# Two-layer adaptive-norm FFN on 8 cores: weight-block sums, low-rank transposes and convolution loads put in another order

**Trace summary.** How to read it: one execution, slowest core, us unless ns; L and a number is a source line. 1 busy time by engine, 2 the same in 40 slices (tenths; PEclk the granted TensorE clock), 3 DMA queues, 4 the chain that set the end, 5 groups by cost and what they waited for, 6 DMA issues and landing times.

```text
span 290.3 us, 5442 instructions; the slowest of 8 cores (287.9 to 290.3 us)
## 1 busy us (share of the span) xinstructions
PE 279.6 (96%) x1693; PEld 270.3 (93%) x1693; DVE 172.2 (59%) x445; ACT 74.0 (25%) x159; POOL 157.0 (54%) x209
## 2 busy tenths in 40 slices
PE   8999999999999999999999989978999998999985
PEld 7899999999999999999999979977999988999974
DVE  0599246848475665543658966597656155563543
ACT  2488421212211111124621042322011310123000
POOL 3099930655523643336249892446841696326970
PEclk9999999999999999999999999999999999999999
DMA  6999384651150407756850852982402896035003
GB/s 172 296 320 363 108 285 138 156 148 40 72 146 20 155 0 184 201 145 130 186 147 0 231 70 74 177 160 64 122 3 108 198 188 102 2 112 179 2 0 145
DMA packets 30907, 38.85 MB, mean 134 GB/s; under 512 B 10576, under 2 KB 21408, under 8 KB 30880
## 3 DMA queue, kind: packets, MB, share of 16 engines
q1 hardware_dynamic: 30560, 38.03, 49.2%
q10 hardware_dynamic: 320, 0.48, 0.5%
HBM read 30.11 MB, written 8.40 MB: 133 GB/s over the span
## 4 chain that ended last, share of the span: by engine, by line
PE 79%; DVE 9%; issue 4%; DMA 4%; SPq 1%; ACT 0%; DVEq 0%; ACTq 0%
PE psB L1281 30%; PE psB L1473 10%; PE psT L1260 9%; PE psB L1385 9%; PE psT L1244 4%; DMA conv_x<-x_scratch 4%; PE psB L1307 4%; PE psB L1463 4%; PE psT L1314 3%; PE psB L1499 3%; DVE stage L1086 2%; DVE Ylo L912 1%; DVE stage_r L1092 1%; DVE small L1045 1%; DVE small L1048 1%
## 5 line engine op out<-in xcount | busy, mean ns | idle before, releaser
L1281 PE MATMUL psB<-Whi,Yhi 128*128 128x384 f32 (+2 forms) x192 | 45.7, 346 | 0.0
L1281 PE MATMUL psB<-Whi,Ylo 128*128 128x384 f32 (+2 forms) x192 | 44.5, 340 | 0.0
L1281 PE MATMUL psB<-Wlo,Yhi 128*128 128x384 f32 (+2 forms) x192 | 44.5, 340 | 0.0
L502 POOL TENSOR_TENSOR Wlo<-stage,Whi 128x290 fp32r<-128x290 f32 (+1 forms) x28 | 30.4, 1122 | 14.3 <-DVE weighted_low L1062 9.1
L1281 PEld LDWEIGHTS psB<-Whi,Ylo 128*128 128x128 f32 x192 | 34.9, 189 | 0.0
L1281 PEld LDWEIGHTS psB<-Wlo,Yhi 128*128 128x128 f32 x192 | 34.8, 189 | 0.0
L1281 PEld LDWEIGHTS psB<-Whi,Yhi 128*128 128x128 f32 x192 | 34.1, 190 | 0.8
L515 POOL TENSOR_TENSOR res<-X,bias 128x256 f32<-128x256 f32 x28 | 19.7, 736 | 27.6 <-DVE outb L947 14.3
L1260 PE MATMUL psT<-taps,conv_x 128*128 128x128 f32 x256 | 31.2, 276 | 1.0 <-DMA conv_x<-x_scratch 1.0
L1260 PEld LDWEIGHTS psT<-taps,conv_x 128*128 128x128 f32 x256 | 30.6, 192 | 1.4 <-issue 1.3
L524 POOL TENSOR_TENSOR res<-res,bias 128x256 f32<-128x256 f32 x32 | 26.4, 859 | 2.1 <-DMA res<-x_scratch 2.1
(11 more groups left out here) (196 smaller groups left out, 570.9 us busy)
## 6 DMA issues: line engine op xcount, KB each, us to landing
stage<-in_l0w SPq DMA_DIRECT2D x8, 580.5 KB, 14.9
stage<-in_l1w SPq DMA_DIRECT2D x8, 580.0 KB, 8.2
x_scratch<-outb SPq DMA_DIRECT2D x8, 512.0 KB, 4.2
conv_x<-x_scratch SPq DMA_DIRECT2D x16, 256.0 KB, 6.4
res<-x_scratch SPq DMA_DIRECT2D x8, 512.0 KB, 6.0
conv_x<-x_scratch SPq DMA_DIRECT2D x16, 254.0 KB, 7.9
X<-in_x SPq DMA_DIRECT2D x7, 512.0 KB, 6.3
out<-outb SPq DMA_DIRECT2D x11, 256.0 KB, 2.2
```

Source lines behind the costliest of these rows:

```text
L502: last = pool.tensor_tensor(Wlo[:, k, piece], stage[:, k, piece], as_f32(Whi[:, k, piece]), ALU.subtract)
L1281: last = mm(psB[:, 3 * par + b, 0:cols], y, w[:, k, BANK0[b]:BANK0[b] + cols], start=(k == 0 and y is yh and w is Whi), stop=(k == KT - 1 ...
```

**Timings so far.**

| | before |
|---|---|
| time, median of 3 runs | 292.76 us (290.98 to 292.88) |
| the profiled execution: its time | 292.19 us |
| the profiled execution: span of the slowest core | 290.3 us (cores 287.9 to 290.3) |
| TensorE matmul busy | 279.6 us (96%) |
| VectorE busy | 172.2 us (59%) |
| ScalarE busy | 74.0 us (25%) |
| GpSimd busy | 157.0 us (54%) |
| granted TensorE clock by core | 0.991 to 0.999 |
| chain that ended last | PE 79%, DVE 9%, issue 4%, DMA 4% |

**Reference program.**

```python
def _L1_ffn_ref(x, gate_w, base_w, base_b, lora_A, lora_B):
    gate_logits = jnp.einsum('bsd,ed->bse', x, gate_w)
    weights, selected = jax.lax.top_k(gate_logits, K)
    weights = jax.nn.softmax(weights.astype(jnp.float32), axis=2).astype(x.dtype)
    result = jnp.einsum('bsd,od->bso', x, base_w) + base_b
    w_full = jnp.sum(jax.nn.one_hot(selected, E, dtype=x.dtype) * weights[..., None], axis=2)
    low = jnp.einsum('bsd,erd->ebsr', x, lora_A)
    lora_out = jnp.einsum('ebsr,eor,bse->bso', low, lora_B, w_full)
    result = result + SCALING * lora_out
    return result
...
    x = x + _L0_ffn_ref(_L0_cond_ref(x, cond_128, ...), ...)
    x = x + _L1_ffn_ref(_L1_cond_ref(x, cond_128, L1_cond_weight, L1_cond_c_weight, fside_S_0), ...)
    return x
```

**Modification.** On VectorE the fourth weight-block sum and the split of the second go ahead of the evacuation of tile 11's convolution. On TensorE `turn(9)`, `turn(n)` and `turn(n + 1)` each go behind one more product; VectorE's `low_ht(n + 1)` and ScalarE's `high_ht(n + 1)` move with them. On the DMA queue the convolution inputs of tiles 14 and 15, the third pair, are issued during the first pair, tile 14's ahead of its stores and tile 15's between them, instead of at the head of the second pair. No operation is added or dropped.

```diff
--- before.py
+++ after.py
@@ -450,16 +450,19 @@
             halves = slice(0, HB), slice(HB, H)
             for q in range(PAIRS):
                 n = FIRST + 2 * q
-                if q < PAIRS - 1:
+                if q == 0:
                     next_x(n, 1, 1)
                     next_x(n + 1, 1, 1)
-                if q == 0:
                     store(n - 1, 1)
                     load_res(n + 1)
+                if q < PAIRS - 2:
+                    next_x(n + 2, 1, 1)
                 sp.wait_ge(half_emitted, 4 * q + 1)
                 store_half(n, halves[0])
                 sp.wait_ge(half_emitted, 4 * q + 2)
                 store_half(n + 1, halves[0])
+                if q < PAIRS - 2:
+                    next_x(n + 3, 1, 1)
                 sp.wait_ge(half_emitted, 4 * q + 3)
                 store_half(n + 1, halves[1])
                 if q < PAIRS - 1:
@@ -842,9 +845,10 @@
                 high_y_sum(4, q)
                 high_ht(n, 1)
                 weigh(n + 1, 1)
+                if q < PAIRS - 1:
+                    split_y(n + 2, 1, range(2))
                 high_ht(n + 1, 1)
                 if q < PAIRS - 1:
-                    split_y(n + 2, 1, range(2))
                     split_y(n + 3, 1, range(2))
 
 
@@ -1151,10 +1155,11 @@
                         dve.wait_ge(t_raw, 2)
                         sum_w(2, w22, w_raw(1))
                     else:
+                        dve.wait_ge(t_raw, 3)
+                        sum_w(4, w21, w_raw(2))
+                        split_w_sum(2)
                         evacuate_conv(n + 2, 0)
                         evacuate_conv(n + 2, 1)
-                        dve.wait_ge(t_raw, 3)
-                        sum_w(4, w21, w_raw(2))
             run(dve, step)
 
             def emit_half(n, h, q, pieces=1):
@@ -1178,7 +1183,6 @@
                     split_y(n + 1, 1, range(2))
                     low_ht(n - 1, 1)
                     add_rest(n - 1)
-                    split_w_sum(2)
                     split_w_sum(4)
                 weigh(n, 1)
                 if q == 0:
@@ -1190,12 +1194,12 @@
                 dve.wait_ge(sum_product, 4 * q + 1)
                 dve.wait_ge(first_copied, q + 1)
                 nc.vector.tensor_tensor(u_sum, psB[:, 4, 0:SUMMED], v_sum, ALU.add).then_inc(u_ready, 1)
-                low_ht(n + 1, 1)
                 if more:
                     evacuate_conv(n + 2, 1)
                     split_y(n + 2, 1, range(1))
                 dve.wait_ge(sum_product, 4 * q + 2)
                 nc.vector.tensor_tensor(v_sum, psB[:, 4, 0:SUMMED], v_sum, ALU.add).then_inc(u_ready, 1)
+                low_ht(n + 1, 1)
                 if more:
                     split_y(n + 2, 1, range(1, 2))
                 add_rest(n)
@@ -1509,16 +1513,16 @@
                 else:
                     pe.wait_ge(emitted, n - 1)
                 product(0, y_block(n, 0), w_block(0, 0)).then_inc(first_product, 1)
+                narrow(n, range(KH, KT))
                 if q == 0:
                     turn(n - 1)
-                narrow(n, range(KH, KT))
                 pe.wait_ge(first_copied, q + 1)
                 product(0, y_block(n, 1), w_block(1, 0), start=False).then_inc(y_used, 1)
                 if q == 0:
                     up(n - 1, 1)
                 narrow(n + 1, range(KH))
+                narrow(n + 1, range(KH, KT))
                 turn(n)
-                narrow(n + 1, range(KH, KT))
                 if q:
                     pe.wait_ge(half_emitted, 4 * (q - 1) + 2)
                 else:
@@ -1531,7 +1535,6 @@
                     pe.wait_ge(half_emitted, 4 * (q - 1) + 3)
                 pe.wait_ge(s_lo, 4 * q + 1)
                 product(4, y_sums(2), w_sums(2)).then_inc(sum_product, 1)
-                turn(n + 1)
                 if more:
                     convolve(n + 2, 1)
                 pe.wait_ge(s_lo, 4 * q + 2)
@@ -1539,6 +1542,7 @@
                 if q == 0:
                     pe.wait_ge(t_lo_pool, 2)
                 product(4, y_sums(3), w_sums(3), start=False).then_inc(sum_product, 1)
+                turn(n + 1)
                 if more:
                     convolve(n + 3, 0)
                 if q:
```

**Predicted.** TensorE was taken to bound the kernel where the change acts, with only 4.9 us of idle holes from 180 us on to win. The terms -1.7 - 1.0 + 0.6 = -2.1 us gave 290.6 us, range 288.6 to 292.5 us.

**After the run.** The edit saved 1.1% of the run time.

| | before | after |
|---|---|---|
| time, median of 4 runs each | 292.08 us (290.98 to 292.88) | 288.69 us (288.66 to 288.99) |
| ratio, with its 95% interval | | 0.9889 (0.9848 to 0.9929) |
| the profiled execution: its time | 292.19 us | 288.99 us |
| its spans, eight cores | 287.9 to 290.3 us | 285.3 to 287.3 us |

The kernel became 3.4 us faster; the interval of the ratio reaches from 2.1 to 4.4 us. The 292.76 us given for the kernel before was the median of three runs; a fourth, beside the new kernel, brought it to 292.08 us.

The account below looks back on a forecast made before the run.

Parts of the forecast that it names:

- A saving over 1%: Whole kernel: faster by over 1%, chance 0.25, against 0.71 for within 1% and 0.04 for slower by over 1%.
- First pair: Transposes of tiles 9 and 10: holes of 1.74 and 1.06 us close, new copy wait about 1.2 us; -1.7 us.
- Second pair: Convolution inputs of tiles 14 and 15 issued some 8 to 14 us earlier: the DMA wait goes, -1.0 us.
- Last pair: Tile 15's gates start about 0.8 us late behind tile 14's later transpose; longer wait for the sum, +0.6 us.
- The feared delay of residual loads: Part of the strongest way to slower (294.0 us): convolution transfers between stores hold back residual loads by over 5 us.

**Why the prediction was right in most of its course and short in its size.**

The main cause of the gain is VectorE's part of the change, the fourth weight-block sum and the second block's split put ahead of tile 11's evacuation, where VectorE had been idle. With that part alone the kernel took 288.63 us, beside 291.68 us for the kernel before on the same chip and 288.69 us for the whole change (ratios to before of 0.9894 and 0.9889). It shortened the first pair's front, from tile 11's second group of convolution matmuls to tile 12's first, from 23.55 to 20.63 us (medians of the cores). VectorE in the kernel before, on its slowest core (start us, us, engine, line, operation, idle before it):

```profile
180.73 0.69 DVE L905 TENSOR_TENSOR mixbuf<-psT,row 128x512 f32<-128x512 f32 x1 [1.97 <-PE psT L1260]
184.09 0.69 DVE L905 TENSOR_TENSOR mixbuf<-psT,row 128x512 f32<-128x512 f32 x1 [2.67 <-PE psT L1260]
184.70 1.75 DVE L1086 TENSOR_TENSOR stage<-stage 128x1536 f32<-128x1536 f32 x1
186.36 0.29 DVE L1056 COPY low_gates<-psB 128x136 f32<-128x136 f32 x1
...
190.70 0.70 DVE L1062 TENSOR_TENSOR weighted_low<-low_gates,small 128x128 f32<-128x128 f32 x1 [0.24 <-DVE small L1048]
```

It sat idle for 1.97 and 2.67 us ahead of the two evacuations, then formed the sum, and only then began tile 9's gates (the chain from `low_gates` to `weighted_low`, for whose result the transpose waits), at 186.36 us, with the result at 191.40 us. In the kernel after, where tile 11's second group starts at the same time (182.03 us for 182.04), the gates begin at 185.68 us and the result is there at 190.00 us. Of these 1.4 us, 0.7 are the earlier start; the other 0.7 come from the chain itself, which ran 4.32 us for 5.04, and no run shows why.

The prediction gave 290.6 us, 2.1 us under before, with a range of 288.6 to 292.5 us; measured were 288.69 us, 3.4 us under before. That this lies inside the range, by 0.1 us, is partly luck. The forecast was counted from 292.76 us, 0.7 us above the median of four, and the saving was 1.3 us too small. A saving over 1% (1.1% was measured) had been given a chance of 0.25. Its terms, one by one:

- First pair, forecast -1.7 us, measured -1.9 us in that stretch on the profiled slowest core (23.39 to 21.50 us). The forecast let the later transpose of tile 9 cover its hole of 1.74 us at the price of a new wait for ScalarE's copy of the first product, 0.6 us won in all, and the moved split and the later transpose of tile 10 close that tile's hole of 1.06 us. The course in the trace was this one: no hole at either transpose, the product behind the copy 0.55 us earlier, and a wait of 1.40 us ahead of it, forecast at 1.2 us. The copy stands behind the split of the transposed rows in ScalarE's list, so it can't start before that transpose. By the Trainium skill, Perfetto Trace Analysis, section "Tensor Engine Instruction (MATMUL, LD_WEIGHTS)", ScalarE and VectorE are strict FIFOs; the trace agrees, with the copy starting 1.04 us after the transpose here (191.81 to 192.85 us) and 1.08 us after it with the transpose early (189.06 to 190.14 us).
- What failed in this step is what it credited. It gave VectorE's part of the change nothing at tile 9 and took the new wait as the price of covering the hole. But with the sums ahead, tile 9's weighted rows are ready at 190.00 us; with the sums alone the hole was down to 0.34 us, with every transpose in its old place. So the 12 matmuls ahead of the transpose cost more than they cover. With only that transpose put back the stretch took 20.59 us instead of 21.51 us, and the kernel 288.02 us, 0.7 us under the whole change. In this stretch the late transposes help only where the sums are late: alone they cut it to 22.37 us and took the kernel from 291.68 to 290.15 us.
- Second pair, forecast -1.0 us from issuing tile 14's and 15's convolution inputs earlier, measured -1.36 us on the slowest core (34.89 to 33.53 us from tile 12's first to tile 14's first convolution). The DMA wait of 1.0 us went, as forecast: tile 14's last input transfer, which landed 0.25 us ahead of that convolution before, landed 19 us ahead of it after. The other 0.35 us (0.25 to 0.35 on the cores that had no DMA wait) were missed: tile 12's transpose in the middle of the narrow product got its weighted rows at 234.47 us for a slot at about 234.5, so the stream of matmuls stretched around it without any wait being listed. The same happens at tile 14's transpose, in the same place of the last pair (the kernel before; start us, us):

```profile
269.38 0.34 PE L1463 MATMUL psB<-Whi,Ylo 128*128 128x392 f32 x1
269.57 0.30 PE L1294 MATMUL psB<-ident,weighted_low 128*128 128x128 f32 x1
269.81 0.42 PE L1463 MATMUL psB<-Whi,Yhi 128*128 128x392 f32 x1
270.06 0.34 PE L1463 MATMUL psB<-Wlo,Yhi 128*128 128x392 f32 x1
```

  From the matmul ahead of the transpose to the second behind it these are 0.68 us; in the kernel after, with the transpose ready long before its slot, the same step takes 0.47 us (268.19 to 268.66 us). So 0.21 us of the 0.35 are seen; where the rest comes from was not taken apart. The kernels with early transposes all have medians of 33.78 to 33.88 us there, those with late ones 33.53 to 33.55.
- Last pair, forecast +0.6 us because the later transpose of tile 14 would hold tile 15's gates back by 0.8 us; measured +0.08 us (34.92 to 35.00 us from tile 15's second convolution to the last matmul). This is the term that was mis-sized most. The gates of tile 15 did start later, by 0.65 us: 0.92 us after the product in front of them began instead of 0.27 (269.32 against 268.40, and 272.29 against 272.02 before). But the product behind the sum came 5.99 us after that start for 5.70 us, 0.29 us later and not 0.6, because the chain of gates ran 0.37 us shorter (4.45 us for 4.82, from its copy to the end of the weighted rows), and the stretching around tile 14's transpose, the 0.21 us told above, went: 0.29 - 0.21 = 0.08 us.

Worked out for the two profiled slowest cores: -1.9 - 1.36 + 0.08 = -3.2 us, against -3.4 us in the medians. A second reason for the size is the metric. On a core without a DMA wait the three stretches give -2.0 - 0.35 + 0.08 = -2.3 us, and the middle core of the timed executions fell by just that, from 288.95 to 286.6 us; the slowest core fell by 2.95 us, from 289.9 to 286.95. The DMA wait does not fall on all cores: in the profiled execution before, one core had 1.0 us of it, one 0.3 us, six none. Taking the early transfers out of the changed kernel left the middle core at 286.7 us (286.6 with them) and moved the slowest from 286.95 to 288.1 us, and the time from 288.69 to 289.81 us. In the kernel before the same transfers alone gave 0.6 us (291.68 to 291.12 us), and on top of the sums alone nothing that can be told (288.63 us with either order). So their worth lies between 0 and 1.1 us by which core is hit, and the intervals of these times are some 0.3% (0.9 us) to either side; it stays open how much of the 3.4 us is theirs.

The parts do not add. In the front of the first pair the sums alone gave 2.9 us, the transposes alone 1.2 us, both 2.0 us: two remedies for the same hole, of which the second takes back 0.9 us of the first.

The feared delay of residual loads did not appear: TensorE waited for no transfer, and GpSimd, which takes them in, waited 0.9 us for them from 180 us on, for 1.1 us before.

**What to carry to other kernels.**

When TensorE waits for a chain on another engine, first empty that engine's list ahead of the chain into its own idle time (here 1.97 and 2.67 us ahead of two evacuations took 3.5 us of sums); that shortens the wait, and cost nothing in any stretch here. Moving the waiting operation behind other work only hides the wait, and everything that stands behind its result in some engine's list (here a copy that a product needs) moves back with it: check each part again once the other is in. And on several cores a wait on a transfer that only one core has counts in the time when it makes that core the slowest (up to 1.1 us here), though the middle core shows nothing of it.

**What the runs showed of the hardware.**

TensorE's clock fell behind holes of 1.7 us. In the profiled execution before, six of the eight cores had a granted clock of 0.50, the lower of the two levels (1.2 of 2.4 GHz), for some 3.5 us, soon after the hole of 1.74 us at tile 9's transpose. Core 0 before (stretch, its length, busy us and count of TensorE matmuls, of weight loads, VectorE, ScalarE, GpSimd, granted clock, DMA share, GB/s):

```profile
190.00:191.00 1.00, 0.28 (x2) 0.21 (x2) 1.00 (x2) 0.00 (x0) 1.00 (x2) 1.00 0.06 19
191.00:192.00 1.00, 1.00 (x6) 0.99 (x6) 1.00 (x2) 0.89 (x3) 0.12 (x1) 0.77 0.28 84
192.00:193.00 1.00, 1.00 (x5) 1.00 (x4) 1.00 (x4) 0.80 (x2) 0.00 (x0) 0.50 1.13 270
...
194.00:195.00 1.00, 1.00 (x5) 1.00 (x4) 1.00 (x2) 0.00 (x0) 0.00 (x0) 0.53 1.19 211
195.00:196.00 1.00, 1.00 (x8) 1.00 (x7) 1.00 (x1) 0.00 (x0) 0.00 (x0) 1.00 1.19 214
```

The matmuls of that stretch took 0.53 us each instead of 0.34. Cores 3 and 6 had the same hole and kept 1.00. The length of the hole alone does not tell: behind the waits of 1.40 and 1.53 us of the changed kernel the clock stayed at 1.00 on all eight cores, while in the changed kernel with all transposes back one core lost it behind a hole of 1.19 us near the start, at 13.3 us, for some 7 us. That core ended 3.1 us behind the next. A stretch of it, in the same columns:

```profile
16.00:18.00 2.00, 2.00 (x8) 1.55 (x8) 1.47 (x4) 1.92 (x4) 1.71 (x3) 0.50 0.99 339
```

By the Trainium skill, TensorE: Matmul & The Clock Gate, section "What's actually happening", a gate passes half or all of the clock's pulses by how busy the array has been; the trace agrees with its two levels. At tile 9's transpose the fall cost little: the first pair's front took 23.54 to 23.58 us on the cores with it and 23.39 and 23.47 us on the two without, because the slower matmuls ran into the hole at tile 10's transpose, which those cores then did not have. In the timed executions of before some 3.8 of eight cores had a mean clock under 0.996, with the transfers alone 4.1, and with the sums or the later transposes none, apart from the one core just told. The cores of before with the lower mean had a median span of 289.1 us, the others 288.85 us. So little of the gain, some 0.3 us by this estimate, can be the clock's; it explains why the holes listed by core differed (2.7 to 4.8 us) while their stretches did so little.
